# Adapter and LayerNorm stage on one core: the up-projection of a batch in two pairs of tiles, with transposes between the pairs

### What is the reference?

```python
# per batch, profile_ids picks the adapter's weights
z = relu(hidden @ Wd + bd)                      # 512x512 @ 512x128
y = hidden + z @ Wu + bu                        # 512x128 @ 128x512
h = (y - mu) * rsqrt(var + EPS) * g + b         # LayerNorm over 512
# then a feed-forward of width 1536 with quantised weights and activations
x = act_qdq(h)
up, gate = act_qdq(x @ Wup.T), act_qdq(x @ Wgate.T)
gate = act_qdq(gate * fixed_qdq_u16(sigmoid(gate)))
return hidden + act_qdq(gate * up) @ Wdown.T    # 16 batches of 512 tokens
```

### Which lines change?

The four tiles of y of a batch are computed as two pairs. In each pair both bias matmuls come first and then both products. In the loop over batches 1 to 14 the first pair stands where y stood, then come the wait for the round's readers (batches 8 to 13) and the transposes of batch b-1, and then the second pair. Batches 0 and 15 have both pairs in a row.

```diff
-            def y_mm(b):
+            def y_mm(b, firsts=(0, 2)):
...
-                for t in range(ST):
-                    wait(pe, y_added, 4 * b + t - 2)
-                    bank = py[(4 * b + t) % 3]
-                    T.matmul(psum[:, bank, :], ones[:, :], bup[r], start=True, stop=False)
-                    T.matmul(psum[:, bank, :], zsb[s][:, t * P:(t + 1) * P], wup[r],
-                             start=False, stop=True).then_inc(y_done, 1)
+                for first in firsts:
+                    two = [(t, py[(4 * b + t) % 3]) for t in (first, first + 1)]
+                    for t, bank in two:
+                        wait(pe, y_added, 4 * b + t - 2)
+                        T.matmul(psum[:, bank, :], ones[:, :], bup[r], start=True, stop=False)
+                    for t, bank in two:
+                        T.matmul(psum[:, bank, :], zsb[s][:, t * P:(t + 1) * P], wup[r],
+                                 start=False, stop=True).then_inc(y_done, 1)
...
-                y_mm(b)
+                y_mm(b, (0,))
                 if b in round_at:
                     pe.wait_ge(part_evac, b - 7)
                 transposes(b - 1)
+                y_mm(b, (2,))
```

### What did one profiled run look like?

One profiled execution on the slowest core, in us unless ns is written; L12 is line 12 of the kernel. 1 busy time (PEld: TensorE's weight loads), 2 busy tenths in 40 slices (PEclk: granted clock), 3 DMA queues, 4 the chain that ended last, 5 costly groups with the idle time before them and its releaser, 6 DMA issues.

```text
span 1652.7 us, 19646 instructions
## 1 busy us (share of the span) xinstructions
PE 1613.3 (98%) x7248; PEld 733.3 (44%) x7248; DVE 1369.4 (83%) x1486; ACT 976.1 (59%) x770; POOL 220.0 (13%) x153
## 2 busy tenths in 40 slices
PE   8998989999999999999999999999998999999999
PEld 3444444444444444444444444444443444444444
DVE  4887788898899988798888888888779989899972
ACT  2565566333233323587787787787567776777630
POOL 1044000000010100121211211100000212222221
PEclk9999999999999999999999999999999999999999
DMA  9662502553557666787777777777796666756621
GB/s 359 222 221 99 198 1 102 204 185 121 170 179 215 190 238 213 272 272 261 265 260 259 264 261 258 258 253 253 295 368 257 252 254 234 279 224 256 235 71 51
DMA packets 107582, 364.90 MB, mean 221 GB/s; under 512 B 11954, under 2 KB 18658, under 8 KB 88050
## 3 DMA queue, kind: packets, MB, share of 16 engines
q1 hardware_dynamic: 98786, 347.15, 59.8%
q10 hardware_dynamic: 8720, 16.78, 2.8%
HBM read 217.72 MB, written 146.17 MB: 220 GB/s over the span
## 4 chain that ended last, share of the span: by engine, by line
PE 79%; DVE 9%; ACT 5%; issue 3%; DMA 2%; POOL 1%; SPq 0%; DVEq 0%; ACTq 0%; POOLq 0%
PE psum L1723 10%; PE psum L1725 10%; PE psum L1724 10%; PE psum L1767 9%; PE psum L1769 9%; PE psum L1768 9%; PE psum L1836 6%; PE psum L1838 6%; PE psum L1837 6%; PE psum L1644 3%; PE psum L1631 2%; DVE wgs L1489 2%; DMA hmem<-up_scr 1%; ACT hmem L960 1%; POOL hmem L687 1%
## 5 line engine op out<-in xcount | busy, mean ns | idle before, releaser
L1723 PE MATMUL psum<-hmem 128*128 128x512 f16 x768 | 291.1, 379 | 0.0
L1724 PE MATMUL psum<-hmem 128*128 128x512 f16 x768 | 291.1, 379 | 0.0
L1725 PE MATMUL psum<-hmem 128*128 128x512 f16 x768 | 291.1, 379 | 0.0
L1767 PE MATMUL psum<-hmem,wgs 128*128 128x512 f16 x672 | 254.7, 379 | 2.4 <-DVE hmem L1261 1.4
L1768 PE MATMUL psum<-hmem,wgs 128*128 128x512 f16 x672 | 254.7, 379 | 0.0
L1769 PE MATMUL psum<-hmem,wgs 128*128 128x512 f16 x672 | 254.7, 379 | 0.0
L1836 PE MATMUL psum<-hmem 128*128 128x512 f16 x532 | 202.4, 380 | 8.5 <-ACT hmem L975 4.4
L1838 PE MATMUL psum<-hmem 128*128 128x512 f16 x532 | 202.3, 380 | 0.0
L1837 PE MATMUL psum<-hmem 128*128 128x512 f16 x532 | 202.2, 380 | 0.0
L1206 DVE CUSTOM_DVE_ANT_0 hmem<-psum,hmem 128x512 f32<-128x512 f32 x192 | 127.5, 687 | 39.8 <-PE psum L1769 37.7
L1395 DVE TENSOR_REDUCE umax<-hmem 128x2048 f32 (+1 forms) x47 | 107.4, 2286 | 51.7 <-ACT wgs L892 47.5
(11 more groups left out here) (202 smaller groups left out, 2669.2 us busy)
## 6 DMA issues: line engine op xcount, KB each, us to landing
gate_scr<-hmem SPq DMA_DIRECT2D x48, 1024.0 KB, 5.1
hmem<-gate_scr SPq DMA_DIRECT2D x48, 1024.0 KB, 7.2
hmem<-up_scr SPq DMA_DIRECT2D x48, 1024.0 KB, 6.6
up_scr<-hmem SPq DMA_DIRECT2D x47, 1024.0 KB, 4.7
hmem<-xT_in SPq DMA_DIRECT2D x16, 1024.0 KB, 5.5
hmem<-x_in SPq DMA_DIRECT2D x16, 1024.0 KB, 6.5
wgs<-g_scr SPq DMA_DIRECT2D x32, 512.0 KB, 7.3
hmem<-xT_in SPq DMA_DIRECT2D x32, 512.0 KB, 4.5
```

The source lines that it names most:

```text
L1723: T.matmul(half[m % 2][:, o, :], hi, ah, start=(kt == 0), stop=False)
L1724: T.matmul(half[m % 2][:, o, :], hi, al, start=False, stop=False)
L1725: last = T.matmul(half[m % 2][:, o, :], lo, ah, start=False, stop=(kt == HK - 1))
L1767: T.matmul(bank[:, g, :], hi, mh, start=first, stop=False, skip_group_check=chained)
```

### How long did it take before?

| | us |
|---|---|
| median of 3 runs | 1653.56 (1653.06 to 1655.1) |
| profiled execution, its time | 1654.52 |
| profiled execution, its span | 1652.7 |
| PE busy, of the span | 1613.3 (98%) |
| DVE busy | 1369.4 (83%) |
| ACT busy | 976.1 (59%) |
| PE waits in 18 to 230 us, the largest: L1652 for DVE L1095 | 7.0 in 3 waits |

### Did it help?

Change in run time: +3.4%.

| | before | after |
|---|---|---|
| median, us | 1654.33 (4 runs, 1653.06 to 1655.65) | 1712.36 (4 runs, 1703.33 to 1715.52) |
| ratio, 95% interval | | 1.034 (1.0325 to 1.0356) |
| profiled execution: time, span, us | 1654.52, 1652.7 | 1713.5, 1711.7 |
| granted clock over the span | 0.993 | 0.973 |
| last transposes of the stage begin at, us | 224.14 | 282.74 |

The kernel is 58 us slower where 24 were forecast. The last transposes begin 58.6 us later and the span is 59.0 us longer, so nearly all of it lies in the first stage. After the change TensorE's lines are L1631 (z), L1664 (round), L1644 (bias), L1646 (product) and L1654 (transposes); the lines of the other engines are unchanged.

A forecast was written before the change was run, and what follows sets the result against it. TensorE was taken to pace most plain batches, and a loop through VectorE and ScalarE those around the rounds. Batches 5 to 7 losing 5 us, plus 20 from the round loops and way out, made 25: 1678 us, range 1664 to 1688.

The forecast's parts named there:

- The direction: Whole kernel: slower by over 0.2%, given a chance of 0.92.
- the loops: First stage: last tile, normalisation, transposes, second pair, about 12.0 us a plain batch; with rounds, a loop through lower_round, 16.45 us before.
- The loop through the rounds: Batches 8 to 13: plus 3.2 us a loop; first two lose 3.2 each, third 2, next two about 3.5 each.
- The step that failed: Loop after lower_round: transposes of 1.97 us, the pair of 2.45 and the end of the statistics, about 6.8 us.
- The plain batches: Batches without a round: about 12.0 us each where it took 10.7; batches 5 to 7 lose about 5 us.
- The way out: After the five loops through the rounds: a loss of 5 us.
- The gain of the pairs: Products and biases of y: half the switches go, about 0.3 us each, 0.6 us a batch, at most 9.6 in 16.
- The other side that was named: TensorE bounds nearly every batch, waits are absorbed, 9.6 us of switches show: 1644 us; chance of faster by over 0.2%: 0.05.

### Why the prediction gave the right sign and half the size

The main cause: the transposes of batch b-1 now stand in the middle of y of b. The place alone, with the tiles computed as before, cost 50 of the 58 us; the pairs alone cost nothing (ratio 0.9988). It acts in two ways. TensorE waits for the normalisation (18.4 us ahead of the transposes, 0.6 before) and, in the six batches with a round of weights, for `lower_round`, VectorE's reading of that round (30.3 us, 7.0 before); and the second half of y waits behind them. And in some of these waits TensorE's granted clock falls to the lower of its two levels, 1.2 GHz: it was 0.51 of full speed over the 9 us behind one such wait, and 0.85 over the stage, where it had been 0.96. With 356 extra matmuls put into the waits, which held the granted clock at 0.98, the kernel took 1688.6 us instead of 1712.4: 24 us was the clock, and the other 33 the longer loop that is left with the clock high. That kernel is called clock-held below.

- **The direction and the loops held.** The forecast was a loop from the last tile of y through normalisation and transposes to the next last tile, and in the rounds one through `lower_round`. The chain of waits after the change shows both, and TensorE is no longer what paces the batches.
- **The loop through the rounds was sized rightly for a high clock.** The forecast was 16.45 plus 3.2 us a turn. With the clock held it took 19.60, 3.15 more. From the transposes of the first round to those of the sixth, 78.6 us before, the clock-held kernel took 92.4: 13.8 more, where the five turns had been put at 15.4.
- **The step that failed: transposes of 1.97 and a second pair of 2.45 were taken from rows at the high clock.** In the turn from the first round to the second they took 3.67 us and 0.96 + 3.71, 3.9 us more, and they stand inside the loop. The whole change took 108.5 us over those five turns, 16.1 more than with the clock held. The last transposes of the stage began 58.6 us later in the change and 36.3 later with the clock held, where 25 was forecast: two thirds of what was missing is the clock, and the rest lies in the plain batches below. The rows for it were there, in the timeline of the kernel before:

```profile
121.53 3.63 PE L1652 MATMUL psum<-ident,hmem 128*128 128x128 f32 x16 [2.52 <-DVE wgs L1095]
...
156.04 3.44 PE L1652 MATMUL psum<-ident,hmem 128*128 128x128 f32 x16 [3.89 <-DVE wgs L1095]
```

  Those are the transposes of batches 7 and 9 behind waits, 3.63 and 3.44 us against 1.91 to 1.97 where TensorE had not waited so. A change forecast to add waits to TensorE had to be charged at those rows. This term is 24 us by the median times and was left at zero. The length of the wait alone does not give it: in the change, the transposes at 120.46 us took 1.97, also behind a wait of 2.52.
- **The plain batches were undersized as well: 5 us was forecast ahead of the rounds.** The last tile of batch 7 ended at 105.1 us before and at 120.4 with the clock held, 15 us later. The forecast's 12.0 us a batch assumed that VectorE keeps up; the pair's tiles come 0.86 us apart and an add and its statistics take 1.3, so an undisturbed turn took 12.57. Batches 1 to 3 were left out and had already cost 1.2 us in the change at the transposes of batch 3 (2.6 with the clock held, where the extra matmuls delay them by more than 1). In the turn in which the shift of the normalisation stood beside a GpSimd operation and took 2.60 us, the batch took 15.0. And the last tile now ends 4.4 us after the transposes begin, which moves it by that much in every comparison; the sum ahead of the rounds left this out.
- **The way out was near.** 5 us was forecast; from the transposes of the sixth round to the last ones of the stage it was 24.0 us before and 30.9 with the clock held, 6.9 more.
- **The gain of the pairs is real and was worth nothing that can be measured here.** A switch cost of 0.3 us and a pair of 2.45 us were forecast; the trace has 2.44 against 2.75 for two tiles. But pairs alone, with the transposes left behind all four tiles, made no measurable difference: in rounds the batch fell from 14.2 to 13.9 us, not by 0.6, and waits for VectorE rose from 9.7 to 16.2 us. The other side that was named, 1644 us from the switches, assumed waits that are absorbed.

With the change in the plain batches alone the kernel lost 24 us (1678.9), and the rounds brought the other 33. Moving the shift ahead of the maximum on VectorE, so that ScalarE could begin sooner, took 1 us off a plain turn and nothing off the first turn through the rounds (1708.2 us in all, not told from the change), and made the kernel before 7.6 us slower. What stays open is which of the shorter waits lower the clock, and why, with the place alone, the clock came back right behind the transposes, while with pairs it stayed low through the second pair.

### What carries over to other kernels?

Before moving work on the engine that sets the pace, find what that work waits for and how long that has been ready: the transposes had 2.7 us of slack and were moved 2.75 us earlier, with half of the next loop behind them. If the change makes TensorE wait, work out the time a second time with the durations of all that follows the wait from rows at the low clock, as they stand in the same trace; if those instructions are part of the loop, they lengthen each turn. Saved TensorE time counts only up to the next dependency: check what each of its turns waits for before a saving per batch is multiplied.

### What did the runs show of the hardware?

- Extra work made the kernel faster: 356 bf16 matmuls of 256 columns, about 0.11 us each in the trace, in TensorE's waits, raised the stage's granted clock from 0.85 to 0.98 and saved 24 us.
- The order of a bf16 bias (3 rows of weights) and an f32 product (128 rows) has a price: two tiles as bias, product, bias, product took 2.75 us, as bias, bias, product, product 2.44. Two bias matmuls in a row took 0.53 us, one before each product 0.32. No run here separates the change of type from the change of shape or from the product following its bias into the same bank.
- A tiny VectorE operation can last until a GpSimd operation beside it ends: the shift of the normalisation (128 x 4) took 0.15 us alone and 2.60 us here, in the kernel before:

```profile
86.67 3.64 POOL L624 TENSOR_TENSOR hmem<-hmem 128x2048 f32<-128x2048 f16 x1
87.73 2.60 DVE L1148 SCALAR_TENSOR_TENSOR hmem<-hmem 128x4 f32<-128x4 f32 x1
```

It ended at 90.33 and GpSimd's at 90.31. The Trainium skill, "SBUF — State Buffer", section "SBUF: two separate sides", says that a VectorE operation with two SBUF inputs and a GpSimd operation that reads SBUF take the shared port pair exclusively, and that the later one waits for the other to end; by that rule nearly all of the shift's 2.60 us is waiting, and the trace agrees: the two ends are 0.02 us apart.
